# Four graph layers on one core: statistics and scales of the norms parted, dense chunks shifted between stages

**Profile.** How to read it: one execution, slowest core, us unless ns; L and a number is a source line. 1 busy time by engine, 2 the same in 40 slices (tenths; PEclk the granted TensorE clock), 3 DMA queues, 4 the chain that set the end, 5 groups by cost and what they waited for, 6 DMA issues and landing times.

```text
span 2667.9 us, 26791 instructions
## 1 busy us (share of the span) xinstructions
PE 1250.7 (47%) x6540; PEld 982.6 (37%) x6540; DVE 1814.1 (68%) x7318; ACT 934.0 (35%) x2617; POOL 1542.3 (58%) x1451
## 2 busy tenths in 40 slices
PE   0474554454353565561245443644552355645530
PEld 0464444343342454441235443533541234323320
DVE  4688888889867766752568635576557755799970
ACT  0375353443332333331235333633452244200100
POOL 2777767772058775007777148774003777437776
PEclk9956787887776767775678775665665576877765
DMA  4311223231135133222012221321221022101110
GB/s 96 98 26 37 54 70 89 56 90 45 47 74 132 36 75 73 70 61 58 5 45 45 59 51 32 75 56 23 70 70 38 21 68 52 38 8 39 39 40 19
DMA packets 76078, 145.31 MB, mean 54 GB/s; under 512 B 43080, under 2 KB 53243, under 8 KB 67059
## 3 DMA queue, kind: packets, MB, share of 16 engines
q1 hardware_dynamic: 30801, 118.87, 18.0%
q0 software_dynamic: 45136, 24.90, 4.4%
HBM read 106.61 MB, written 64.65 MB: 64 GB/s over the span
## 4 chain that ended last, share of the span: by engine, by line
DVE 30%; POOL 26%; PE 15%; ACT 14%; issue 12%; DMA 2%; SPq 1%; DVEq 0%; ACTq 0%; POOLq 0%
POOL Xs L581 18%; DVE Y L1636 7%; POOL out L588 7%; ACT dbuf L1038 5%; DVE st L1522 5%; PE psT L716 4%; ACT Y L1038 3%; ACT HT L1020 2%; PE psM L760 2%; DVE dbuf L1552 2%; ACT tmpB L1038 1%; DVE dbuf L1555 1%; DVE tmpA L1464 1%; PE psO L738 1%; SPq L450 1%
## 5 line engine op out<-in xcount | busy, mean ns | idle before, releaser
L581 POOL DMA_INDIRECT Xs<-xt,rep_i x600 | 667.0, 1112 | 544.6 <-DMA xt<-bx 362.7
L1020 ACT ACTIVATE HT<-psT 128x500 f32<-128x500 f32 (+1 forms) x456 | 259.9, 575 | 860.3 <-PE psT L716 859.2
L716 PE MATMUL psT<-ident,dbuf 125*128 125x125 f32 x800 | 170.0, 367 | 502.9 <-DVE dbuf L1555 256.4
L581 POOL DMA_INDIRECT Y<-gt,rep_i x200 | 208.8, 1044 | 254.3 <-DVE mcol L1262 193.7
L716 PEld LDWEIGHTS psT<-ident,dbuf 125*128 125x128 f32 x800 | 127.5, 192 | 561.8 <-ACT dbuf L1038 295.3
L1636 DVE TENSOR_TENSOR_SCAN Y<-same,Y 125x40 f32<-125x40 f32 x1600 | 302.8, 274 | 1.5
L585 POOL DMA_INDIRECT Xs<-in_x,src_i x200 | 223.2, 1116 | 60.8 <-issue 60.8
L1030 ACT ACTIVATE sm<-sm,epsc 125x32 f32<-125x32 f32 (+2 forms) x88 | 28.1, 319 | 545.4 <-DVE sm L1529 545.4
L588 POOL DMA_INDIRECT out<-xdg,sct_i x120 | 132.3, 1102 | 102.6 <-DVE mcol L1262 66.4
L1522 DVE BATCH_NORM_STATS2 st<-Xs 125x6 f32<-125x64 f32 x800 | 103.2, 210 | 115.0 <-DMA Xs<-xt,rep_i 115.0
L716 PE MATMUL psT<-ident,Y 125*128 125x125 f32 x400 | 82.0, 348 | 199.9 <-DVE Y L1555 154.3
(11 more groups left out here) (441 smaller groups left out, 3315.0 us busy)
## 6 DMA issues: line engine op xcount, KB each, us to landing
din<-in_x SPq DMA_DIRECT2D x25, 960.0 KB
out<-dbuf SPq DMA_DIRECT2D x50, 480.0 KB
xdg<-xt SPq DMA_DIRECT2D x16, 1200.0 KB
xt<-xdg SPq DMA_DIRECT2D x11, 1200.0 KB
Xs<-xt,rep_i POOLq DMA_INDIRECT x600
ea_s<-in_edge_attr SPq DMA_DIRECT2D x1, 6250.0 KB, 23.8
Y<-ea_s SPq DMA_DIRECT2D x5, 1200.0 KB
gt<-tmpA SPq DMA_DIRECT2D x5, 1200.0 KB
```

The lines of the kernel that those rows point to most:

```text
L581: nc.gpsimd.indirect_dma_start(dst, None, table, bass.IndirectOffsetOnAxis(ap=index[:, t:t + 1], axis=0), bounds_check=highest[rows], oob_ ...
L716: last = nc.tensor.transpose(bank[:, q * P:(q + 1) * P], pairs(src, col + 2 * q), ident[0:P, 0:P])
L1020: nc.scalar.activation(HT[:, k % 2, 0:n * P], psT[k % 2][:, 0:n * P], ACT.Copy).then_inc(s_ht, 1)
```

**Timings so far.**

| | before |
|---|---|
| median of three runs | 2673.21 us |
| profiled execution, its own time | 2669.49 us |
| its span in the trace | 2667.9 us |
| VectorE busy | 1814.1 us (68%) |
| GpSimd busy | 1542.3 us (58%) |
| TensorE matmul busy | 1250.7 us (47%) |
| ScalarE busy | 934.0 us (35%) |
| chain that ended last | VectorE 30%, GpSimd 26%, TensorE 15%, ScalarE 14%, issue 12% |

**Task.**

```python
edge_index = jnp.stack([src, dst])                       # 25000 edges, sorted by dst; x is 100000 x 64
h = jnp.maximum(_layernorm(x, axis=-1), 0.0)
x = x + _L0_gnn_ref(h, edge_index, ...)                  # graph convolution with degree norms
h = jnp.maximum(_layernorm(x, axis=-1), 0.0)
x = x + _L1_gnn_ref(h, edge_attr_64, edge_index, ...)    # sum of h[src] + edge rows, then a two-layer MLP
h = jnp.maximum(_layernorm(x, axis=-1), 0.0)
x = x + _L2_gnn_ref(h, ...)                              # mean over neighbours, two products, relu
h = jnp.maximum(_layernorm(x, axis=-1), 0.0)
x = x + _L3_gnn_ref(h, edge_index, ...)                  # 4-head attention and a two-hop mean
```

**Patch.**

`stats` and `scales` of a norm are called apart, with other work of VectorE between them, and their small tile `sm` gets two slots. TensorE's results are asked for later in VectorE's order. The last turn of stages 0 to 3 has no dense work that is begun in it, and dense chunks stand at the start of stages 1, 2 and 3 (9, 5, 1, 5, 5 by stage). In the last turns of stages 2 and 3 VectorE normalises all five units of the source rows. After stage 3 the clearing of `Y` is signalled group by group (`s_yz`) and the gathers of stage 4 wait for their group's. The orders of ScalarE, TensorE and the DMA queue follow.

```diff
-    sm = sb("sm", [P, 6, GC])
+    sms = sb("sm", [P, 2, 6, GC])
+    def first_of(g):
+        return VU if g < G - 1 else GU
...
+                        pool.wait_ge(s_yz, g + 1)
                         group(g, stage * G + g, s_gx, lambda t, s: gather(Y[:, t, :], gt, ROWS, rep_i_l, t, s))
...
+            dense_lin()
+            dense_relu()
             for g in range(G):
-                dense_lin()
-                if g > 0:
-                    mlp(sums_at(1, g - 1), Y, (g - 1) * GC, GU)
-                if g == G - 1:
-                    boundary_sums(Y)
-                    mlp(sums_at(1, g), Y, g * GC, GU)
-                    mlp(sums_at(1, G), bs, 0, 1, 1)
-                dense_relu()
+                if g < G - 1:
+                    dense_lin()
+                else:
+                    boundary_sums(Y)
+                mlp(sums_at(1, g), Y, g * GC, GU)
+                if g < G - 1:
+                    dense_relu()
+            mlp(sums_at(1, G), bs, 0, 1, 1)
...
+            slots = {"dd": 0, "a": 0, "b": 0, "d": 1, "e": 1}
...
-            def chunk_norm():
-                stats(at(dout), DC)
+            def mid_stats():
+                stats("d", at(dout), DC)
+
+            def mid_first():
                 scales("d", n_d, DC)
                 first_units(dh, dout, n_d, "d")
...
+            def whole_chunk(last=False):
+                chunk_lin()
+                mid_stats()
+                if not last:
+                    chunk_stats()
+                mid_first()
+                if not last:
+                    chunk_scales()
+                chunk_relu()
...
-            for g in range(G):
-                chunk_lin()
-                chunk_norm()
-                src_scales(1, g)
+            whole_chunk()
+            chunk_first()
+            for g in range(G):
+                src_stats(1, g)
+                if g > 0:
+                    chunk_relu()
+                    chunk_first()
+                src_scales()
+                step(normed(tmpA[:, :, :], cols(Xs, g), n_e, GU))
                 dve.wait_ge(s_ea[g], 32)
-                step(normed(tmpA[:, :, :], cols(Xs, g), n_e, GU))
                 chain(v.tensor_tensor(cols(Y, g), cols(Y, g), tmpA[:, :, :], ALU.add))
+                scan(Y, g, True)
+                if g < G - 1:
+                    chunk_lin()
+                    mid_stats()
+                else:
+                    mark("ct")
...
-            for g in range(G):
-                src_scales(2, g)
-                src_first(g)
-                if g == G - 1:
+            whole_chunk()
+            for g in range(G):
+                if g > 0:
                     own_result(g - 1)
                 own_scales(g)
-                if g == G - 1:
-                    own_first(g)
+                src_stats(2, g)
+                src_scales()
+                src_first(g, first_of(g))
                 add_positive(cols(Xs, g), GU)
                 scan(Y, g, True)
...
             for g in range(G):
-                chunk_lin()
-                src_scales(3, g)
-                src_first(g)
-                take_scores(Sd, g)
-                mark("xa")
+                src_stats(3, g)
+                if g > 0:
+                    chunk_relu()
+                    chunk_first()
+                src_scales()
+                src_first(g, first_of(g))
                 if g < G - 1:
-                    chunk_norm()
+                    next_stats(g + 1)
+                    chunk_lin()
+                    next_first()
+                    mid_stats()
                 take_scores(S, g)
                 dve.wait_ge(s_hc, g + 1)
                 scan(Y, g, True)
...
+            v.memset(Y[:, 0:GC, :], 0.0).then_inc(s_yz, 1)
+            mark("st")
+            for k in range(1, G):
+                v.memset(Y[:, k * GC:(k + 1) * GC, :], 0.0).then_inc(s_yz, 1)
 
             softmax()
             for c in range(LAST_CHUNKS):
-                chunk_lin()
-                chunk_norm()
-                if c < LAST_CHUNKS - 1:
-                    chunk_scales()
-                chunk_relu()
+                whole_chunk(c == LAST_CHUNKS - 1)
```

More of the change, by code:

```diff
@@ L510, in _ @@
             for g in range(G):
[L511 to L516, removed]
+                x_store(2, g, xd[g % 2])
+                if g + 2 < G:
+                    x_stored()
+                    x_load(2, g + 2, g % 2)
             boundary_store(xt[0], bx)
@@ L703, in _, with ready @@
             done(nc.tensor.transpose(psS[0:1, 384:384 + P], c8[:, 0:1], ident[0:P, 0:P]))
-            def ready(k, name):
-                if k < VU:
+            def ready(k, name, first=VU):
+                if k < first:
                     pe.wait_ge(s_first[name], see.add("first_" + name))
@@ L740, in products, with lin @@
                 return last
-            def lin(src, col, units, w, r, name="e"):
+            def lin(src, col, units, w, r, name="e", first=VU):
                 for k in range(units + 1):
                     if k < units:
-                        ready(k, name)
+                        ready(k, name, first)
                         transposes(src, col + UC * k)
@@ L823, in boundary_sage, with score @@
                 products(bank, evacuated(), W_NEIGH, 1).then_inc(s_o, 1)
-            def score(src, col, units, v, n=UC // 2, name="e"):
+            def score(src, col, units, v, n=UC // 2, name="e", first=VU):
                 for k in range(units + 1):
@@ L969, in _ @@
             score(bh, 0, 1, 1, 1)
+            dense_lin()
+            score(tmpB, 0, GU, 1, name="a")
+            dense_relu()
             for g in range(G):
[L971 to L976, removed]
+                if g < G - 1:
+                    dense_lin()
+                score(Y, g * GC, GU, 0, first=first_of(g))
+                if g < G - 1:
+                    score(tmpB, 0, GU, 1, name="a")
+                    dense_relu()
+            boundary_sums(Y)
             hold()
@@ L1042, in at, with lin @@
                 return lambda j: t[0:P, col + j, :]
-            def lin(units, dst, src, name, scales):
+            def lin(units, dst, src, name, scales, first=VU, root_at=None, n=0, slot=1):
                 scales_of(name)
                 for k in range(units + 1):
-                    if VU <= k < units:
+                    if k == root_at:
+                        root(n, slot)
+                    if first <= k < units:
                         normed(dst, src, scales, UC * k, UC).then_inc(s_h, 1)
@@ L1051, in lin, with relu @@
                         unit()
-            def relu(units, dst, src, name, scales, between=None):
+            def relu(units, dst, src, name, scales):
                 scales_of(name)
                 for k in range(units + 2):
-                    if k == 2 and between:
-                        between()
                     if VU <= k < units:
@@ L1067, in relu, with mlp @@
                 see.add("o", units)
-            def mlp(units, n=UC // 2, between=None):
+            def mlp(units, n=UC // 2, root_at=None):
                 bank = evac(n)
                 for u in range(units):
-                    if u == 1 and between:
-                        between()
+                    if u == root_at:
+                        root(DC)
                     free[bank] = (s_m, see.value("m") + 2)
@@ L1108, in dense_lin, with dense_relu @@
                 lin(DU, at(dh), at(din), "dd", n_dd)
-            def dense_relu(between=None):
-                relu(DU, at(dh), at(dout), "d", n_d, between)
+            def dense_relu():
+                relu(DU, at(dh), at(dout), "d", n_d)
             def join():
@@ L1130, in join, with src_lin, dst_lin @@
                 nc.scalar.activation(dinvs[:, :], dinvs[:, :], ACT.Sqrt, bias=ones[0:P, 0:1]).then_inc(s_degr, 1)
+            def src_lin(g, first=VU, root_at=None, n=0, slot=1):
+                lin(GU, at(Y, g * GC), at(Xs, g * GC), "e", n_e, first, root_at, n, slot)
+            def dst_lin():
+                lin(GU, at(tmpB), at(xdg), "a", n_a[0])
             join()
             boundary_norm()
-            root(DC)
+            root(DC, 0)
             for g in range(G):
@@ L1159, in _ @@
                     root(DC)
+                    root(DC, 0)
                     dense_relu()
-                    root(DC)
-                    dense_lin()
[L1163 to L1175, removed]
-                else:
-                    next_rows()
-                if g == G - 1:
+            dense_lin()
+            root(DC)
+            root(DC, 0)
+            dense_relu()
+            for g in range(G):
+                root(GC)
+                see.add("nb_e")
+                if g < G - 1:
+                    dense_lin()
+                    mlp(GU, root_at=3)
+                    root(DC, 0)
+                    dense_relu()
+                else:
                     see.add("o")
                     mlp(GU)
```

(101 more changed lines are left out.)

172 lines of the change are left out of this document (85 added, 87 removed).

**Effect.** Run time went down by 3.8%.

Four runs of the changed kernel took 2558.42 to 2578.45 us, median 2573.45 us, beside 2673.36 us for the kernel before; the ratio is 0.9618, 95% interval 0.9577 to 0.966. The profiled execution took 2558.42 us (span 2556.8 us, before 2667.9 us).

What follows compares the result with a forecast made beforehand. The prediction took VectorE's program order with its waits to bound stages 1 and 3, no engine being full. Its terms, 110 + 60 + 10 + 20 = 200 us, took 2673 us to 2473 us, range 2400 to 2560 us.

Steps and rivals of the forecast that it cites:

- the term of 110 us for hidden waits: All stages: parting statistics from scales and asking later hides about half of VectorE's 221 us in four waits, 110 us.
- the term of 60 us for the dense work taken out of the last turns of stages 1 and 3: Stages 1 and 3: a chunk's work moves from the last turns to VectorE's wait for first gathers, about 30 us each.
- The smaller terms: Stage 2's last turn perhaps 10 us shorter; stage 4's early gathers and no chunk end before the softmax, about 20 us.
- 65 were forecast: Stages 1 and 3 should give most of the gain, some 65 us each.
- No engine was full in stages 1 and 3: Stages 1 and 3: VectorE, the fullest, is busy 310 of 452 and 271 of 465 us; its program order with waits bounds.
- The way in which the time could have ended slower: Stages 0 and 3: results left in four banks hold TensorE up, turns some 10 us longer, about 2700 us; slower, chance 0.05.
- What the forecast said of the gathers: Stage 1: gathers, slowed where the scans run, become a second limit near 60 us a turn.

**Why the prediction was wrong.**

The forecast was 2473 us, 200 us less than before, with a range of 2400 to 2560 us; 2573 us were measured. The direction was right and the size was twice the measured one. Two of the four terms of its sum failed.

**The main cause of what was measured** is the new order of stage 3 (statistics and scales parted, scores and results taken later, no dense work in its last turn). It shortened the stage from 470.7 to 386.7 us. With that stage's order put back alone, and with it half a chunk between stage 3 and the softmax, the kernel took 2680.4 us, ratio 1.0022 to the kernel before (0.9996 to 1.0048), so all the rest of the change together gives nothing. Of the 84 us, 51 are the parting: with the statistics and scales of stage 3's norms back to back the stage took 438.0 us and the kernel 2623.2 us. Counted from one chunk's statistics to the next one's, the stage's middle turns fell from 90.5 to 67.8 us, three of them making 68 us, and the last turn from 101 to 69 us, while the start grew by 16 us for the chunk put there.

**The first step that failed is the term of 110 us for hidden waits.** The forecast took four rows of VectorE's waits, 221 us (for the roots of three norms and for the second product of a dense chunk), and said that half of it would go. Half did go: those four kinds of wait fell to 122 us. But the sum took each microsecond out of those rows as one off the path, and asked of none what would be waited for in its stead, or whether it was on the path at all: some 30 us of the root waits lay in stage 2, where VectorE waited 92 us for gathers besides. Counted by turns, the term came to about 70 us. The middle turns gained 41 us in stage 1 and 68 in stage 3, and stage 0 gained 5; the middle turns of stage 2 lost 33, and the chunks of stage 4 some 2.5 us each.

**The second is the term of 60 us for the dense work taken out of the last turns of stages 1 and 3.** It came to about 8 us. The forecast put the moved chunk where VectorE waits for the first gathers and so gave its new place no price. The trace of the kernel before has only 22.7 us of such waiting at the start of stage 3 and none at the start of stage 1. In stage 3 the last turn got 32 us shorter and the start 16 us longer. In stage 1 the last turn, from its source statistics to the end, took 71.5 us before and 71.1 after, as its chunk had already been done ahead of these statistics, and what fills the turn is scan, five units of the MLP one after another, and the store; the stage's start took 84 us instead of 76, with a wait of 23.9 us for a load in it (see below).

The smaller terms held: stage 2's last turn was forecast 10 us shorter and got 11, stage 4 20 us and got 13.

Three orders of the change lost time that the forecast didn't price. Each was changed alone:

- *The next chunk's statistics stood ahead of the second product.* The change takes the statistics of the next chunk before the first units of the second norm. This hides a root's wait, of 2 us on average in stage 0 and of 0.4 us in stage 4, and lays 5 us of statistics and 2.6 us of waiting for a load that was just issued in front of a product which VectorE then waits for bare. A chunk in stage 4 takes 42.4 us instead of 39.8, and a turn of stage 0 takes 108 us, hardly less than its 109.3. With these statistics taken after the first units, and their scales after the product's results (an order that the kernel before did not have either), a chunk took 36 us and the kernel 2499.3 us, 74 less. The forecast had spread this term over all stages.
- *Stage 2's turns.* The forecast looked at the last turn alone and gave it 10 us. That was right (from the last source statistics to the end of the stage 67 us for 79), but the order that serves the last turn was given to all turns. There it asks for the own rows' results as soon as their products have been started, 14.6 us of waiting in a turn. Turns went from 59 us, near the gathers' pace of 56, to 67 us, and the stage became 23 us longer. With the order of before in these turns the kernel took 2554.0 us and the stage 366.7 us.
- *One load in stage 1.* The chunk that stands at the start of the stage asks for the next chunk's rows at once, and their load lay behind 6.4 MB of edge rows: 23.9 us of waiting. With this load ahead of three of the five edge loads the kernel took 2552.6 us. This is one reason why stage 1 gave 34 us where 65 were forecast; the others are the last turn and one middle turn at the lower clock of TensorE, 75.5 us beside 64.3.

With all three changed together the kernel took 2474.3 us. That this is the forecast's number is in part luck. Against the kernel before, stage 3 gave 85 us there and stage 1 gave 44, where the forecast had 65 for each, stage 2 gave nothing where it had 10, and the stretches ahead of stage 1 and stage 4 gave 34 and 38 us, part of it by an order better than that of before.

**What held.** No engine was full in stages 1 and 3, and VectorE's order with its waits was what bounded them. The 13 us of stage 4 stand although its chunks had become longer; with the chunk end back ahead of the softmax, and stage 3's order with it, stage 4 took 353.1 us for 322.5. The way in which the time could have ended slower, results left in the ring of four banks holding TensorE up by 10 us a turn, did not happen: turns of stages 0 and 3 are shorter, not longer.

**What the forecast said of the gathers** was right in size, near 60 us a turn in stage 1 (59.9 in the trace), and mostly wrong in its reason. It had them slowed where the scans run; there they lost 9 us in the stage, and 29 us beside other instructions of VectorE, see the last section. In the changed kernel they were no second limit yet, as VectorE never waited for them in stage 1; with the load moved it did, for 8.6 us.

**What to carry to other kernels.**

A wait that is moved is not a wait that is gone. When an instruction is taken forward to cover one latency, ask what stands behind it in the same engine's order: 5 us of covering work and a load's 2.6 us in front of a product that nothing else covers cost more than the root's wait of 0.4 to 2 us that they hid. Put the covering work behind the last instruction that another engine is waiting for. Before work is moved into a gap, measure the gap: a chunk put at the start of stage 3, where VectorE had waited 22.7 us for gathers, made that start 16 us longer. And price a change of order in every turn that runs it, not only in the one for which it was made; in stage 2 the last turn gained 11 us and the four turns before it lost 33. When an operand is asked for sooner, look at its load as well: what was prefetched under other work may now be issued just before its use, behind whatever the queue already holds.

**What the runs showed of the hardware that was not expected.**

**Gathers stall under VectorE instructions that read two SBUF operands, and once a stage under a whole run of scans.** GpSimd's and VectorE's timelines of the changed kernel, one stretch of stage 1:

```profile
902.93 3.09 POOL L591 DMA_INDIRECT Xs<-xt,rep_i  x1 [0.30 <-issue]
906.33 2.56 POOL L591 DMA_INDIRECT Xs<-xt,rep_i  x1 [0.30 <-issue]
```

```profile
902.33 2.82 DVE L1571 TENSOR_TENSOR tmpA<-Xs,n_e 125x2560 f32<-125x2560 f32 x1
905.19 2.82 DVE L1572 SCALAR_TENSOR_TENSOR tmpA<-tmpA,n_e 125x2560 f32<-125x2560 f32 x1
```

A gather that takes 1.00 us elsewhere took 3.09 and 2.56 us here, and each ended 0.87 or 0.88 us after the VectorE instruction that ran beside it (905.15 and 908.01 us). The next one, beside L1863, took 2.55 us and ended 0.87 us after it. Beside VectorE instructions of 125x512 with one operand in PSUM, gathers kept to 1.00 us. The scans that follow here, a run of 64 short ones with two SBUF operands each, made them about 1.08 us. But in each of the stages 1 to 3 one run of scans held a single gather to its end:

```profile
851.54 8.81 POOL L591 DMA_INDIRECT Xs<-xt,rep_i  x1 [0.30 <-issue]
```

```profile
850.40 9.09 DVE L1672 TENSOR_TENSOR_SCAN Y<-same,Y 125x40 f32<-125x40 f32 x64
```

It ended 0.86 us after the run. This run took 9.09 us and the one that gathers passed took 12.83; why some runs let gathers through is left open. The Trainium skill, "SBUF — State Buffer", section "SBUF: two separate sides", says that VectorE and GpSimd share one pair of ports by a lock that is held for a whole instruction, taken by a VectorE instruction with two SBUF inputs against a GpSimd one that reads SBUF. For the long instructions the trace agrees: the delay has the length of what is left of one instruction (2.82 us long). The gather held for 8.81 us is another case, as it stayed behind through many short scans.

**A turn of stage 1 takes 11 us more or less by TensorE's clock.** Two turns of the changed kernel with the same work (windows; the last three columns are the granted clock, the DMA share and GB/s):

```profile
951.00:1015.00 64.00, 42.47 (x222) 30.51 (x221) 54.83 (x219) 26.46 (x62) 50.90 (x43) 0.79 0.32 78
1015.00:1091.00 76.00, 55.41 (x226) 41.02 (x224) 55.70 (x225) 26.86 (x63) 28.09 (x23) 0.59 0.25 63
```

In the slower turn the products of the MLP ran at a granted clock of 0.50 (1052 to 1090 us), which is the 1.2 of the two levels 1.2 and 2.4 GHz, at 6.67 us a unit where the turn before has 3.76. TensorE had been idle for 12 us ahead of either turn's products, so what decides between the two is left open. As a root lies behind three units of it in ScalarE's order, VectorE waited 9.71 us for that root. Of four such turns none, one or two take some 75 us by kernel: this may be the source of the runs' spread, 0.8% for the changed kernel and 0.1% for the one before (0.3% in thirteen later runs of it), but it was read from single traces only and is not shown.
